# Mixture-of-experts blocks of 128 rows instead of 256 in a transformer layer on eight cores

**Profile.** How to read it: one execution, slowest core, us unless ns; L and a number is a source line. 1 busy time by engine, 2 the same in 40 slices (tenths; PEclk the granted TensorE clock), 3 DMA queues, 4 the chain that set the end, 5 groups by cost and what they waited for, 6 DMA issues and landing times.

```text
span 3370.5 us, 63430 instructions; the slowest of 8 cores (3153.9 to 3370.5 us)
## 1 busy us (share of the span) xinstructions
PE 2878.1 (85%) x14545; PEld 1289.7 (38%) x14545; DVE 1910.6 (57%) x5595; ACT 1670.9 (50%) x2843; POOL 1746.9 (52%) x1667
## 2 busy tenths in 40 slices
PE   3689989989989989889889999658997888986798
PEld 2333333333334334333333343213443444443343
DVE  5647666667667667676667667664443222221255
ACT  3446676666666676666676666650222222221100
POOL 0017777777777777777777777770112222221011
PEclk9799999999999999999999999769998899998899
DMA  5520232232322232222233320618653566558796
GB/s 184 175 82 11 42 54 42 48 52 44 48 47 44 48 49 47 48 48 48 47 45 49 45 40 12 102 32 217 155 133 129 209 252 250 186 146 194 199 367 239
DMA packets 89262, 354.80 MB, mean 105 GB/s; under 512 B 15264, under 2 KB 36912, under 8 KB 66880
## 3 DMA queue, kind: packets, MB, share of 16 engines
q0 software_dynamic: 45408, 204.76, 27.6%
q1 hardware_dynamic: 43488, 145.88, 13.1%
HBM read 430.85 MB, written 135.88 MB: 168 GB/s over the span
## 4 chain that ended last, share of the span: by engine, by line
PE 63%; DVE 10%; issue 8%; POOL 7%; ACT 4%; another core or an unknown queue 4%; DMA 3%; DVEq 1%; ACTq 0%; SPq 0%; POOLq 0%
PE bank L537 23%; PE bank L633 7%; PE bank L1029 6%; PE bank L582 6%; PE bank L1153 5%; PE bank L1040 4%; PE bank L1502 4%; POOL acc L784 4%; DVE sc L658 3%; PE bank L1637 2%; DVE orun L708 2%; DVE oout L695 2%; PE tbank L445 2%; ACT pp L756 2%
## 5 line engine op out<-in xcount | busy, mean ns | idle before, releaser
L537 PE MATMUL bank<-xnt,wsl 128*128 128x512 bf16 x4864 | 1263.5, 385 | 10.7 <-ACT xnt L452 10.7
L658 DVE TENSOR_SCALAR_CACHE_REDUCE sc<-bank 128x512 f32<-128x512 f32 (+1 forms) x1344 | 887.2, 661 | 382.3 <-PE bank L582 269.7
L784 POOL TENSOR_TENSOR acc<-acc,pp 128x512 f32<-128x512 f32 (+3 forms) x768 | 819.7, 1067 | 170.3 <-ACT acc L747 44.5
L756 ACT ACTIVATE pp<-sc,nb 128x512 bf16<-128x512 f32 (+1 forms) x1344 | 872.7, 687 | 42.0 <-PE bank L633 35.9
L537 PEld LDWEIGHTS bank<-xnt,wsl 128*128 128x128 bf16 x4864 | 475.5, 99 | 554.5 <-issue 47.3
L633 PE MATMUL bank<-pp,v 128*128 128x512 bf16 (+1 forms) x1344 | 506.0, 377 | 163.1 <-DVE orun L704 67.9
L582 PE MATMUL bank<-q,k 128*128 128x512 bf16 (+1 forms) x1344 | 510.0, 380 | 0.0
L780 POOL TENSOR_TENSOR acc<-pp 128x512 f32<-128x512 bf16 x288 | 342.1, 1188 | 273.5 <-DVE accb L716 215.3
L789 POOL TENSOR_TENSOR acc<-acc,acc 128x512 f32<-128x512 f32 x240 | 304.5, 1269 | 51.1 <-POOL acc L784 49.6
L1057 DVE TENSOR_TENSOR td<-sil,bank 128x512 bf16<-128x512 f32 x62 | 42.6, 688 | 419.1 <-PE bank L1040 236.1
L747 ACT ACTIVATE acc<-acc,al 128x512 f32<-128x512 f32 x288 | 205.5, 714 | 109.5 <-POOL acc L789 108.8
(11 more groups left out here) (162 smaller groups left out, 3143.9 us busy)
## 6 DMA issues: line engine op xcount, KB each, us to landing
xt<-x_seq SPq DMA_DIRECT2D x44, 1024.0 KB
yb_s<-yst SPq DMA_DIRECT2D x38, 1024.0 KB
wsl<-wqkv_t POOLq DMA_DIRECT2D x48, 512.0 KB, 5.9
wgc<-wg POOLq DMA_DIRECT2D x32, 512.0 KB, 5.3
wuc<-wu POOLq DMA_DIRECT2D x32, 512.0 KB, 5.8
wdc<-wd POOLq DMA_DIRECT2D x32, 512.0 KB, 5.3
h_s<-xt SPq DMA_DIRECT2D x12, 1024.0 KB, 12.8
ht<-h_s SPq DMA_DIRECT2D x12, 1024.0 KB, 10.1
```

Source lines behind the costliest of these rows:

```text
L537: ins = E.matmul(banks[gn % 2][:], wsl[w_buf(h, kind)][:, i * 128:(i + 1) * 128], xnt[:, i * nTT * 128 + n * 512: i * nTT * 128 + (n + 1) ...
L658: E.tensor_scalar(sc[s % NS][:, 0:N], banks[2 + s % 3][:, 0:N], 1.0, None, ALU.mult, ALU.max, accum_out=cm[n % 2][:, col:col + 1]).then_in ...
L756: E.activation(pp[e % NP][:, 0:N], sc[e % NS][:, 0:N], AF.Exp, bias=nb_ap[n % 3][:], scale=1.0).then_inc(*sc_exp.tick(e))
L784: E.tensor_tensor(dst[:, j0 * 128:512], dst[:, j0 * 128:512], pp[a % NP][:, 0:512 - j0 * 128], ALU.add).then_inc(*sum_pl.tick(a))
```

**Old kernel.**

- three timed runs: 3373.44, 3456.83, 3491.9 us (median 3456.83)
- the profiled execution: 3372.1 us, its span 3370.5 us, slowest core 7
- spans of cores 0, 2, 4, 6 (role 0): 3153.9, 3155.7, 3223.1, 3268.3 us
- spans of cores 1, 3, 5, 7 (role 1): 3298.0, 3300.2, 3360.2, 3370.5 us
- busy on core 7: PE 2878.1 us (85%), DVE 57%, ACT 50%, POOL 52%
- granted TensorE clock: 0.951 on core 7, 0.950 to 0.965 on the others

**Task.**

```python
# x: [4, 4096, 2048] float32, 16 heads of 128, causal; 8 experts, top 2, M = 512; shared expert of 1024
x = x + attn(layernorm(x)) @ W_out.T + b_out
h = layernorm(x)
logits = h @ gate_w.T
topk_vals, topk_idx = top_k(logits, 2)
w = softmax(topk_vals)
y = sum over the two chosen e of  w_e * (silu(h @ Wg[e]) * (h @ Wu[e])) @ Wd[e]
y = y + silu(h @ sWg) * (h @ sWu) @ sWd
out = x + y
```

**Patch.** Blocks have 128 rows: 47 for role 0, 31 for role 1, one tile in each. The tables for blocks and rows are cut to match, and row tile `b + 2` is now gathered after the gate and up matrices of block `b`. The loads of a block wait for block `b - 2` as before, which is now two tiles and not four tiles back. Two of the four output products of the first tile move into the last slots of attention, with the load of the bias row ahead of them. The first three turned row tiles of stage 6 are loaded between the last result stores of stage 5. The loads of the shared expert's second half (`sgu1`) are issued at block `NBK - 5` and not at `NBK - 3`.

```diff
-RB = 256
+RB = 128
...
     def attn_tensor(E):
...
                 values_pe(E, s - LAV)
+            if s in (nB + LAV, nB + LAV + 2):
+                first_out_proj_pe(E, (s - nB - LAV) // 2)
...
     def attn_gpsimd(E):
...
+                E.dma_start(out=bout_bf[:], in_=bout_row).then_inc(*bo_ld.tick("b", by=16))
         E.wait_ge(*wo_ld.last())
         end_stage(E)
...
-    NT5 = 2 * NBK
+    NT5 = NBK
...
+    def first_out_proj_pe(E, oc):
+        if oc == 0:
+            E.wait_ge(*pj_act.at(group_list[-1]))
+            E.wait_ge(*pj_act.at(group_list[-2]))
+            E.wait_ge(*bo_ld.at("b"))
+            E.wait_ge(*wo_ld.end())
+            E.wait_ge(*ag_ld[0].at(0))
+        out_proj_pe(E, 0, oc)
...
     def load_we(E, bound, b, kind):
         j = 3 * (b % 2) + kind
         if b >= 2:
-            done = (g_pe, u_pe)[kind].at(("r", 2 * b - 3)) if kind < 2 else y_pe.at((2 * b - 3, 3))
+            done = (g_pe, u_pe)[kind].at(("r", b - 2)) if kind < 2 else y_pe.at((b - 2, 3))
...
     def s5_gpsimd(E):
...
         for b in range(2, NBK):
-            load_rows(E, xmax, 2 * b)
             load_we(E, wmax, b, 0)
-            load_rows(E, xmax, 2 * b + 1)
             load_we(E, wmax, b, 1)
+            if b + 2 < NT5:
+                load_rows(E, xmax, b + 2)
             load_we(E, wmax, b, 2)
-            if b == NBK - 3:
+            if b == NBK - 5:
                 E.dma_start(out=sgu1[0][:], in_=swg[1]).then_inc(*sg_ld[0].tick("w", by=16))
                 E.dma_start(out=sgu1[1][:], in_=swu[1]).then_inc(*sg_ld[1].tick("w", by=16))
...
     def s5_sync(E):
...
+            t = i - (NT5 - 5)
+            if t == 0:
+                for k in range(NXT6):
+                    E.wait_ge(*xt_st[k].end())
+            if 0 <= t < 3:
+                load_turned(E, t)
...
     def s6_sync(E):
-        for k in range(NXT6):
-            E.wait_ge(*xt_st[k].end())
         for k in range(2):
             E.wait_ge(*sh_st[k].end())
-        for t in range(min(3, nQT)):
-            load_turned(E, t)
-        E.wait_ge(*y_pe.at((2 * last_odd + 1, 3)))
+        E.wait_ge(*y_pe.at((last_odd, 3)))
```

More of the change, by code:

```diff
@@ L29 @@
 MAX_OWN = 20
-RB = 256
+RB = 128
 MAX_BLK = (MAX_OWN * 256 + NEXP * (RB - 1)) // RB
 FAR = 65536.0
-RCW = 8 + 8 + 16 + 64 + MAX_BLK + 2 * MAX_BLK + 1
+RCW = 8 + 8 + 20 + 64 + MAX_BLK + MAX_BLK + 1
 END = "the end"
@@ L200, in role_program @@
     NBK = (2 * OWN + NEXP * (RB - 1)) // RB
-    NPE = OWN // RB
     def sem(name):
@@ L280, in role_program @@
     bt = as_("bt", [128, 40], F32)
-    xidx = as_("xidx", [128, 2 * NBK], I32)
-    xids = as_("xids", [128, 2 * NBK], I32)
+    xidx = as_("xidx", [128, NBK], I32)
+    xids = as_("xids", [128, NBK], I32)
     tid_sb = as_("tid_sb", [128, nQT], I32)
@@ L335, in role_program @@
     SCRT = nQT - 3 if nQT % 3 else nQT - 2
-    scr = [xt_6[SCRT % 3][:, j * 256:(j + 1) * 256] for j in range(4)]
+    scr = [xt_6[SCRT % 3][:, j * 512:(j + 1) * 512] for j in range(4)]
     stage_done = sem("stage_done")
@@ L1035, in gu_pe @@
             E.wait_ge(*sw_ld[1].end())
-        if key[0] == "r" and key[1] % 2 == 0:
-            b = key[1] // 2
+        if key[0] == "r":
+            b = key[1]
             E.wait_ge(*we_ld[3 * (b % 2) + 1].at(b))
@@ L1119, in s4_gpsimd @@
         wait_stages(E, 1)
-        E.dma_start(out=bout_bf[:], in_=bout_row).then_inc(*bo_ld.tick("b", by=16))
         E.dma_start(out=gate_bf[:], in_=gate_wt).then_inc(*const_ld[1].tick("gate", by=16))
@@ L1133, in s4_gpsimd, with out_proj_pe @@
                     in_=tid_sb[:, t:t + 1], in_offset=None).then_inc(*tl_st[t % 3].tick((t, j), by=16))
+    def out_proj_pe(E, t, oc):
+        g, c0 = t // 2, (t % 2) * 128
+        n = 4 * t + oc
+        if n >= 2:
+            E.wait_ge(*op_dve.at(((n - 2) // 4, (n - 2) % 4)))
+        ps = banks[n % 2]
+        E.matmul(ps[:], ones1[:], bout_bf[0:1, oc * 512:(oc + 1) * 512], start=True, stop=False)
+        for i in range(16):
+            ins = E.matmul(ps[:], ag[g % 2][:, i * 256 + c0: i * 256 + c0 + 128],
+                           wout_sb[:, i * H + oc * 512: i * H + oc * 512 + 512],
+                           start=False, stop=(i == 15))
+        ins.then_inc(*op_pe.tick((t, oc)))
+    def first_out_proj_pe(E, oc):
[6 more added lines that the diff above has]
+        out_proj_pe(E, 0, oc)
     def s4_tensor(E, turn):
         wait_stages(E, 1)
-        E.wait_ge(*bo_ld.at("b"))
         for item in order4:
@@ L1141, in s4_tensor @@
                 t = item[1]
[L1142 to L1156, removed]
+                if t % 2 == 0 and t > 0:
+                    E.wait_ge(*ag_ld[t // 2 % 2].at(t // 2))
+                for oc in range(2 if t == 0 else 0, 4):
+                    out_proj_pe(E, t, oc)
             elif kind == "tx":
@@ L1229, in role_program @@
     fall = rc_sb[:, 8:16]
[L1230 to L1233, removed]
+    full = rc_sb[:, 16:36]
+    before = rc_sb[:, 36:100]
+    blk = rc_sb[:, 100:100 + NBK]
+    rows5 = rc_sb[:, 100 + MAX_BLK:100 + MAX_BLK + NBK]
     pcol = rc_sb[:, RCW - 1:RCW]
@@ L1298, in block_tables @@
         step(E, E.tensor_copy(cnt, banks[2][:, 16:24]))
-        g3 = s0[:, 0:8 * 16].rearrange("p (e j) -> p e j", e=8)
-        step(E, E.tensor_tensor(g3, cnt.unsqueeze(2).to_broadcast([128, 8, 16]),
-                                full.unsqueeze(1).to_broadcast([128, 8, 16]), ALU.is_gt))
+        g3 = s0[:, 0:8 * 20].rearrange("p (e j) -> p e j", e=8)
+        step(E, E.tensor_tensor(g3, cnt.unsqueeze(2).to_broadcast([128, 8, 20]),
+                                full.unsqueeze(1).to_broadcast([128, 8, 20]), ALU.is_gt))
         step(E, E.tensor_reduce(nb, g3, axis=AX.X, op=ALU.add))
@@ L1321, in block_tables @@
         step(E, E.tensor_reduce(eb, v3(s0), axis=AX.X, op=ALU.add))
-        same = s3[:, 32:32 + NBK]
-        wrow = s3[:, 64:64 + NBK]
+        same = s3[:, 64:64 + NBK]
+        wrow = s3[:, 128:128 + NBK]
         step(E, E.tensor_scalar(wrow, eb, 128.0, pcol, ALU.mult, ALU.add))
@@ L1331, in block_tables @@
         step(E, E.tensor_tensor(v3(s2), v3(s1), bc(off), ALU.mult))
-        first = s3[:, 96:96 + NBK]
-        lim = s3[:, 128:128 + NBK]
+        first = s3[:, 192:192 + NBK]
+        lim = s3[:, 256:256 + NBK]
         step(E, E.tensor_reduce(first, v3(s2), axis=AX.X, op=ALU.add))
@@ L1336, in block_tables @@
         step(E, E.tensor_reduce(lim, v3(s2), axis=AX.X, op=ALU.add))
[L1337 to L1343, removed]
+        rw, out_of = s0[:, 0:NBK], s1[:, 0:NBK]
+        step(E, E.tensor_add(rw, rows5, first))
+        step(E, E.tensor_tensor(out_of, rw, lim, ALU.is_ge))
+        step(E, E.scalar_tensor_tensor(rw, out_of, FAR, rw, ALU.mult, ALU.add))
+        E.tensor_copy(xidx[:], rw).then_inc(*ix_dve.tick("x"))
     def token_tables(E):
@@ L1471, in s5_sync @@
             E.wait_ge(*y_dve.at((i, 3)))
-            at = 2 * int(list_block(i // 2, NBK)) + i % 2
+            at = int(list_block(i, NBK))
             E.dma_start(out=yb_s[at * 128:(at + 1) * 128, :], in_=yst[i % 3][:]).then_inc(
                 *y_st[i % 3].tick(i, by=16))
+            t = i - (NT5 - 5)
[4 more added lines that the diff above has]
+                load_turned(E, t)
     def s5_tensor(E, turn):
@@ L1484, in s5_tensor @@
             elif kind == "gu":
-                b = i // 2
+                b = i
                 E.wait_ge(*tp_act.at(("x5", i, 1)))
-                if i % 2 == 0:
-                    E.wait_ge(*we_ld[3 * (b % 2)].at(b))
+                E.wait_ge(*we_ld[3 * (b % 2)].at(b))
                 gu_pe(E, ("r", i), xtt[i % 4], we[b % 2][0], we[b % 2][1])
@@ L1492, in s5_tensor @@
             elif kind == "y":
-                b = i // 2
-                if i % 2 == 0:
-                    E.wait_ge(*we_ld[3 * (b % 2) + 2].at(b))
+                b = i
+                E.wait_ge(*we_ld[3 * (b % 2) + 2].at(b))
                 E.wait_ge(*tp_act.at(("td", "r", i)))
@@ L1734, in route_constants @@
         NEXP - e,
-        np.arange(16) * RB,
+        np.arange(20) * RB,
         (e[None, :] < e[:, None]).reshape(-1),
         list_block(np.arange(MAX_BLK), nbk)]).astype(np.float32)
-    tiles = 2 * list_block(np.arange(2 * MAX_BLK) // 2, nbk) + np.arange(2 * MAX_BLK) % 2
-    rows = (tiles[None, :] * 128 + p).astype(np.float32)
+    rows = (list_block(np.arange(MAX_BLK), nbk)[None, :] * RB + p).astype(np.float32)
     return np.ascontiguousarray(np.concatenate(
```

**Predicted.** TensorE was taken to bound stage 5 of the slowest core; -82 + 50 + 25 + 10 - 12 - 15 = -24 us, or -61 with proportional hitches, likeliest near -40, giving 3355 us, range 3250 to 3435.

**After the run.** The changed kernel took 3282.96 us in the median (3274.92 to 3412.63, 4 runs) against 3415.14 us (3367.13 to 3491.9, 4 runs). On 3370 us that is 90 us. The profiled execution has a span of 3273.4 us against 3370.5 us, 97 us less.

What follows compares the result with a forecast made beforehand.

Steps and rivals of the forecast that it cites:

- the hitches: Stage 5, late semaphores during indirect DMA bursts, 4.2 us each: 50 us more if every tile has one, 13 if in proportion.
- Seven tiles fewer, 82 us: Stage 5 of the slowest core: 38 tiles become 31, at 11.7 us each, 82 us less.
- a new expert's matrices: Stage 5: matrices must land one tile after issue, about 4 us of wait at each of six or seven changes, 25 us.
- the second block's matrices at the start: Start of stage 5: the matrices of block 1 cost 10 us more.
- the 12 to 15 us: Stage 5: lead for a new expert's 4 MB of gate and up matrices, which take 17 us at 243 GB/s.
- The two moves, 27 us forecast: End of attention and start of stage 6: 15 us and 12 us less.
- At the end of attention: The 8.1 us wait for the bias goes and two products of 17 matmuls fill idle slots, together 15 us less.
- At the start of stage 6: The 22.8 us wait for turned rows goes, but only 12 us of it is kept as gain.
- the shared expert's down matrices: Start of stage 6: released nearer to the end, so only 12 of the 22.8 us wait counts as gain.

Runs made afterwards that it cites:

- the two moves alone: The kernel before, blocks of 256 rows, with two output products moved into attention and turned rows loaded during stage 5: 3347.54 us, against 3361.9 to 3370.9 us.
- the blocks alone: The changed kernel with blocks of 128 rows but output products, bias load and turned-row loads put back: 3290.38, 3294.43 and 3306.89 us, ratio 0.979 to the kernel before.

**Why the time fell by 90 us, and where the prediction went wrong.**

The measured time, 3283 us, lies in the predicted range of 3250 to 3435 us, 72 us below the forecast of 3355 us. A gain of more than 2%, which came, had been given 0.40, against 0.46 for one within 2%. The range was wide enough to hold the result; the reason given for the size was wrong, and about 40 us of gain were forecast where 90 came.

**The main cause: the hitches, the step that failed.** In the kernel before, GpSimd issues seven indirect DMAs in a row once per block of 256 rows, over 8.5 us where nothing delays them. On one of the two dies VectorE and ScalarE then start 3.5 to 3.8 us late on the results of other engines (ScalarE's copy after 6.72 us of waiting instead of 3.25 us), so that a tile takes 15.9 us instead of 11.7; the other die runs the same burst without it. The prediction said that this burst "now comes with every tile", 31 hitches for 19, 50 us more, or 13 more in proportion to the number of indirect DMAs. The change does not repeat the burst, it shortens it: five indirect DMAs per tile, in 6.0 us. In the profiled execution of the changed kernel no odd core has it in any tile after the start of stage 5. The slowest core went from 3370.5 to 3273.3 us while an odd core of the die without them (core 3) went from 3300.2 to 3271.2 us, so 68 of the 97 us between the two profiled executions are the hitches. Before, the slowest core took 520.7 us from its first to its last down product against 462.6 us on that other core, 58 us for 17 bursts, and 12 us more at the start of stage 5. This was tested both ways. With blocks of 256 kept and only the second row gather moved to the next tile, so that the burst is five and two, the kernel fell from about 3367 us to 3317 us and both dies were alike. With blocks of 128 and two tiny index loads added in every second tile, to make seven, one die had the hitches again, and the kernel took 3305 and 3311 us, its odd cores there 3304 and 3296 us in the first execution against 3272 and 3278 us on the other die. It is no chance of single executions either: the kernel before ran 14 times beside these experiments, and each time both odd cores of the same die of its chip took 3354.9 us or more.

The rows before already held the warning: odd cores of the same role took 3298.0 and 3300.2 us on one die, 3360.2 and 3370.5 us on the other, with nearly the same clock (0.957 to 0.959 and 0.951 to 0.952). The tile period of 27.6 us per block was read on core 7 alone and taken for the program's own; on core 1 a block takes 23.4 us.

**Seven tiles fewer, 82 us: right, but mostly given back.** On core 3, where no block has the hitch, stage 5 shrank by 28.5 us. The rest went into waits for a new expert's matrices. The prediction put those at 25 us, about 4 us at each of six or seven changes of expert, plus 10 for the second block's matrices at the start. The second was met in size: the way to the first down product grew by 11.1 us. But on this core it was not the matrices. TensorE waited 15.8 us for a copy of ScalarE, which stood for 18.35 us before a remote signal while GpSimd issued fifteen indirect DMAs in a row. The forecast wait is seen on core 7, 8.4 us for the second block's gate matrix. The first was mis-sized: 82 - 28.5 is 53.5 us. This is what the sum leaves over; measured by itself it is 60 us, for with the matrices of new experts not loaded (44 MB, seven experts) stage 5 on core 7 took 371.1 us instead of 431.4. Of these, 43.9 us are waits, 6 us at each change, and 16 us are what the products then take longer.

The mechanism was as said: a block's buffers come free two tiles before they are needed again, no longer four. GpSimd works in order, and so the gate and up loads of block b are issued only after the down load of block b - 1, which waits for the down product of the tile three back. So the gate load goes out 9.8 us before its product in a tile without a wait (2767.03 to 2776.79 us on core 7 of the changed kernel), less than the 12 to 15 us that the prediction reckoned with. And since even and odd blocks walk different halves of the list, two neighbouring blocks can both have a new expert, with the second one's loads behind the first one's in GpSimd's DMA queue. Timeline of the changed kernel, core 7:

```profile
2801.41 3.61 PE L1031 MATMUL bank<-we,xtt 128*128 128x512 bf16 x16 [1.02 <-DMA we<-wgc,widx]
...
2802.18 0.99 POOL L1438 DMA_INDIRECT we<-wgc,widx  x1 [0.27 <-issue]
...
2803.44 1.00 POOL L1438 DMA_INDIRECT we<-wuc,widx  x1 [0.27 <-issue]
...
2826.92 6.19 PE L1031 MATMUL bank<-we,xtt 128*128 128x512 bf16 x16 [9.14 <-DMA we<-wgc,widx]
```

The tile at 2801.41 us has a new expert, and the next one too. Its gate load is issued at 2802.18 us and its product starts 24.7 us later, after 9.14 us of idleness; the up load beside it landed after 29.7 us. From 2790 to 2833 us this core's DMA engines were busy for a share of 0.97 and moved 345 GB/s, 11.68 MB of it in GpSimd's queue.

Part of the price is in no list of waits, the clock behind each wait: the sixteen matmuls then take 6.19 us instead of 3.62 us, and the granted clock from 2826 to 2829 us was 0.50. From 2640 to 2990 us it was 0.95 on this core, against 1.00 on core 3 of the kernel before from 2640 to 3000 us. The Trainium skill, page "TensorE: Matmul & The Clock Gate", section "What's actually happening", says that the throttled state is the default and that activity releases it, with 1.2 and 2.4 GHz as the two levels; the trace agrees (6.19 against 3.62 us). The Trainium skill, page "DMA: Bandwidth & Descriptors", section "Anatomy of one DMA — SWDGE (gpsimd) path", gives 2.0 us plus the bytes over 436 GB/s for one DMA, by which an estimate for one matrix of 2.1 MB is 6.8 us; the load above took far longer, since it stood behind others.

**The two moves, 27 us forecast.** Alone they brought about 20 us: on the die without hitches the odd cores came to 3276 and 3280 us, from 3297 to 3306 us. In the whole change on core 3 they brought less. At the end of attention 15 us were forecast and 7.6 came: the 8.1 us wait for the bias went and the first product starts 12.0 us earlier, but the last output product is only 7.6 us earlier, since stage 4 itself, counted from its first product, grew by 4.4 us. At the start of stage 6, 12 us were forecast and 9.2 came, of which 5.2 were given back in stage 6 and after it: the first matmuls after the wait took 1.86 and 1.91 us for four instead of 1.03 us, which is part of it; the rest is not explained. On core 7 the 22.8 us wait for turned rows went, and 16.1 us came back as a wait before the first shared down product. The prediction expected such a wait, for the shared expert's down matrices. The load that ended it was another, of the first tile's saved half of the shared expert (128 KB, issued at 3066.8 us, landed after 29.3 us); the second down matrix had landed some 2 us before it (issued at 3061.0 us, landed after 32.8 us). With the two moves alone this wait was 8.5 and 9.3 us.

**The terms together, on core 3:** -82 + 53.5 + 11.1 - 7.6 - 9.2 + 5.2 = -29 us, and -68 us of hitches on the die that set the time, together -97 us, which is the difference of the profiled spans. The 53.5 and the 68 are differences of such spans themselves, so the sum closes by the way it is made; their checks are the 60 us of the experts' loads left out and the 50 us of the one gather moved. Two misses worked against each other: the hitches were put at +13 to +50 us and came out at -68, the matrices at +25 and came out at +53.5.

What stays open: why one die has the hitches, and what in the burst makes them, its count, its length, or what it moves. Bursts of six were not tried. They come in blocks that move 1.1 MB of the software queue's data and in blocks that move 7.4 MB, so the expert matrices are not needed for it. Bursts of five are not wholly free of late signals: with the blocks alone one core had three late copies of ScalarE, and with the experts' loads left out one had two. Nor is the changed kernel as a whole: at the start of stage 5, where fifteen or more indirect DMAs are issued in a row, cores 0 to 3 of its profiled execution show waits for a remote signal (8.3 and 8.6 us of ScalarE on cores 0 and 2, 18.5 and 18.35 us on cores 1 and 3), and cores 4 to 7 none. So with five the hitches are rare, and no safe length is shown.

**What to carry to other kernels.**

Compare the cores of the same role before a stall is taken for a property of the program: a hitch that only one die has can set the time of a kernel, and here it went by spreading a burst of indirect DMAs that no core waits for. Halving a block's rows saved seven tiles here, but it also halves the time in which the next block's operands can arrive: price the loads at the new lead, the slower clock behind each wait included. A producer that issues in order passes its latest wait on to all loads behind it.

**What was not expected of the hardware.**

- With seven indirect DMAs issued back to back by GpSimd, in about 8.5 us, VectorE and ScalarE started 3.5 to 3.8 us late on one die (ScalarE's wait of 6.72 us instead of 3.25 us), once per burst. With five in 6.0 us it happened in single tiles, two or three times on one core in two of the runs.
- On two chips the die differed: cores 1 and 3 on one, 5 and 7 on the other, each the same in all seven executions of the kernel before.
- Index loads of 128 entries of 4 bytes were enough to complete the burst: two of them brought 83.7 us of remote waits back to ScalarE on core 5.
